# Token table of both routings from three fp16 one-hot operations with the blocks innermost; turned context ahead of masks in cross attention

### What is the reference?

```python
# cross attention, twice (16 heads of 16 features)
scores = einsum('bhqd,bhkd->bhqk', q, k) / sqrt(16)
ctx = einsum('bhqk,bhkd->bhqd', softmax(scores), v)      # "context" below
x = layernorm(x + (ctx @ Wo + bo))
# layer 0 routing: every token goes to its 4 best of 8 experts
topk_weights, topk_indices = top_k(softmax(x @ router_w), 4)
# layer 1 routing: every expert takes its 512 best tokens, a token keeps one expert
_, top_idx = top_k(softmax(xt @ Wg).T, 512)
```

### Which lines change?

The one-hot matrices are stored with the eight blocks of a group innermost (`[P, size, GROUP]` in place of `[P, GROUP, size]`). `low`, `high`, the counting numbers (copied once per routing by ScalarE into `numbers`, each repeated eight times) and the token numbers are fp16. A group is three `tensor_tensor` operations: two comparisons and a multiplication of the low one-hots by the token numbers, in place of one comparison and eight small `tensor_scalar`. TensorE reads both operands of the table's matmuls with a step of eight elements. Five of the weight pieces move from between the groups to the stretch after the slot counts. In cross attention ScalarE copies the turned context of pair p-1 before the first two masked copies of q for pair p+1, not after them.

```diff
@@ -982,10 +982,10 @@
                 if more:
                     k_hi(p + 1, 1 - u)
                 exp(p, 1)
-                if more:
-                    split_q(p + 1, 1 - u, (0, 1))
                 if before:
                     ctxT_hi(p - 1)
+                if more:
+                    split_q(p + 1, 1 - u, (0, 1))
                 exp(p, 2)
                 if more:
                     split_q(p + 1, 1 - u, (2, 3))
@@ -1322,27 +1322,39 @@
         self.routed, self.count = routed, routed.k * NB
         columns = routed.columns
         self.whole, self.digit = sb("slot_whole", [P, self.count], U32), sb("slot_digit", [P, self.count], U32)
-        self.low, self.high = sb("slot_low", [P, self.count]), sb("slot_high", [P, self.count])
+        self.low, self.high = (sb(n, [P, self.count], F16) for n in ("slot_low", "slot_high"))
+        self.numbers, self.token_value = sb("numbers", [P, max(P, columns), GROUP], F16), sb("token_value", [P, NB], F16)
+        self.numbers_ready, self.low_marked = sem("numbers_ready"), sem("low_marked")
 
 
         def hot(name, size, buffer=None):
             if buffer is None:
-                return sb(name, [P, GROUP, size], F16)[:]
-            return buffer[:, 0:GROUP * size].rearrange("p (g c) -> p g c", g=GROUP)
+                return sb(name, [P, size, GROUP], F16)[:]
+            return buffer[:, 0:GROUP * size].rearrange("p (c g) -> p c g", g=GROUP)
 
         spent = [buffer[:].rearrange("p b e o -> p (b e o)") for buffer in spent]
         one, two = (spent[0], spent[0][:, GROUP * P:]) if spent else (None, None)
         self.hot_low = [hot("hot_low0", P, one), hot("hot_low1", P, two)]
         self.hot_high = [hot("hot_high0", columns, spent[1] if spent else None), hot("hot_high1", columns)]
-        self.value, self.upper, self.empty = (sb(n, [P, columns]) for n in ("value_at", "upper_half", "empty"))
+        if spent:
+            rest = spent[1][:, GROUP * columns:(GROUP + 6) * columns].bitcast(F32)
+            self.value, self.upper, self.empty = (rest[:, n * columns:(n + 1) * columns] for n in range(3))
+        else:
+            self.value, self.upper, self.empty = (sb(n, [P, columns]) for n in ("value_at", "upper_half", "empty"))
         self.TABLE = ps("TABLE", [P, columns])
         self.hot_ready, self.hot_used = sem("hot_ready"), sem("hot_used")
+
+    def scalar(self, act, mem):
+        size = max(P, self.routed.columns)
+        act.activation(self.token_value[:], mem.token_value, ACT.Copy)
+        act.activation(self.numbers[:], mem.counting[:, 0:size].unsqueeze(2).to_broadcast([P, size, GROUP]), ACT.Copy)\
+            .then_inc(self.numbers_ready, 1)
 
     def tensor(self, pe, between=lambda g: None):
         for g in range(self.count // GROUP):
             pe.wait_ge(self.hot_ready, g + 1)
             for i in range(GROUP):
-                last = pe.matmul(self.TABLE[:], self.hot_low[g % 2][:, i, :], self.hot_high[g % 2][:, i, :],
+                last = pe.matmul(self.TABLE[:], self.hot_low[g % 2][:, :, i], self.hot_high[g % 2][:, :, i],
                                  start=(g == 0 and i == 0), stop=(g == self.count // GROUP - 1 and i == GROUP - 1))
             last.then_inc(self.hot_used, 1)
             between(g)
@@ -1354,17 +1366,20 @@
         dve.tensor_copy(self.low[:], self.digit[:])
         link(dve.tensor_scalar(self.whole[:], self.whole[:], 7, None, ALU.logical_shift_right))
         link(dve.tensor_copy(self.high[:], self.whole[:]))
+        dve.wait_ge(self.numbers_ready, 1)
         for g in range(self.count // GROUP):
             after(dve, self.hot_used, g - 1)
-            dve.tensor_tensor(self.hot_low[g % 2], mem.counting[:, 0:P].unsqueeze(1).to_broadcast([P, GROUP, P]),
-                              self.low[:, GROUP * g:GROUP * (g + 1)].unsqueeze(2).to_broadcast([P, GROUP, P]),
-                              ALU.is_equal)
-            for i in range(GROUP):
-                n = GROUP * g + i
-                last = dve.tensor_scalar(self.hot_high[g % 2][:, i, :], mem.counting[:, 0:columns],
-                                         self.high[:, n:n + 1], mem.token_value[:, n % NB:n % NB + 1],
-                                         ALU.is_equal, ALU.mult)
-            last.then_inc(self.hot_ready, 1)
+            mine = slice(GROUP * g, GROUP * (g + 1))
+            dve.tensor_tensor(self.hot_low[g % 2], self.numbers[:, 0:P, :],
+                              self.low[:, mine].unsqueeze(1).to_broadcast([P, P, GROUP]),
+                              ALU.is_equal).then_inc(self.low_marked, 1)
+            dve.tensor_tensor(self.hot_high[g % 2], self.numbers[:, 0:columns, :],
+                              self.high[:, mine].unsqueeze(1).to_broadcast([P, columns, GROUP]), ALU.is_equal)
+            dve.wait_ge(self.low_marked, g + 1)
+            at = GROUP * g % NB
+            dve.tensor_tensor(self.hot_low[g % 2], self.hot_low[g % 2],
+                              self.token_value[:, at:at + GROUP].unsqueeze(1).to_broadcast([P, P, GROUP]),
+                              ALU.mult).then_inc(self.hot_ready, 1)
         dve.wait_ge(self.hot_used, self.count // GROUP)
         link(dve.tensor_copy(self.value[:], self.TABLE[:]))
         dve.tensor_scalar(self.upper[:], self.value[:], 0.0, None, ALU.is_gt)
@@ -1561,14 +1576,20 @@
 
     def tensor(pe, piece):
         pieces = 4 * (E - LATE)
-        first = 8
+        first, middle = 8, 13
         for n in range(first):
             piece(n)
         pe.wait_ge(chosen_done, 1)
         count_rows(pe, mem, chosen, BEFORE, TILES).then_inc(counted, 1)
+        for n in range(first, middle):
+            piece(n)
         groups = table.count // GROUP
-        share = [first + (pieces - first) * g // groups for g in range(groups + 1)]
+        share = [middle + (pieces - middle) * g // groups for g in range(groups + 1)]
         table.tensor(pe, lambda g: [piece(n) for n in range(share[g], share[g + 1])])
+
+    def scalar(act):
+        soft.scalar(act)
+        table.scalar(act, mem)
 
     def vector(dve):
         link = chained(dve, chain)
@@ -1594,7 +1615,7 @@
             numbers.slots(dve, link, marks[:], k)
         table.vector(dve, link, mem, numbers.slot)
 
-    return {"tensor": tensor, "scalar": soft.scalar, "vector": vector}
+    return {"tensor": tensor, "scalar": scalar, "vector": vector}
 
 
 BITS = 30
```

More of the change, by code:

```diff
@@ L984, in step @@
                 exp(p, 1)
+                if before:
+                    ctxT_hi(p - 1)
                 if more:
                     split_q(p + 1, 1 - u, (0, 1))
-                if before:
-                    ctxT_hi(p - 1)
                 exp(p, 2)
```

### What did one profiled run look like?

How to read it: one execution, slowest core, us unless ns; L and a number is a source line. 1 busy time by engine, 2 the same in 40 slices (tenths; PEclk the granted TensorE clock), 3 DMA queues, 4 the chain that set the end, 5 groups by cost and what they waited for, 6 DMA issues and landing times. The chain is left out here.

```text
span 2463.0 us, 61114 instructions
## 1 busy us (share of the span) xinstructions
PE 1970.0 (80%) x21420; PEld 1596.1 (65%) x21421; DVE 1512.1 (61%) x2852; ACT 1316.7 (53%) x2225; POOL 1264.4 (51%) x1236
## 2 busy tenths in 40 slices
PE   5877776899855799999999999947959899701696
PEld 3555544667632579999999998936846676501585
DVE  5999984777739543434434434356847777576665
ACT  4666645788733544444444444425647878520354
POOL 4777754666610345545545545432236666450585
PEclk8999977999968899999999999968979999855798
DMA  2111101010044423223223233230010000170221
GB/s 75 40 39 38 38 22 48 28 34 26 22 146 162 144 42 51 48 48 52 46 49 52 46 50 50 44 79 29 34 56 27 27 26 30 45 245 4 58 79 37
DMA packets 111920, 136.30 MB, mean 55 GB/s; under 512 B 11644, under 2 KB 100351, under 8 KB 111808
## 3 DMA queue, kind: packets, MB, share of 16 engines
q0 software_dynamic: 31680, 48.25, 10.7%
q1 hardware_dynamic: 71328, 77.33, 9.6%
q10 hardware_dynamic: 8800, 9.18, 1.1%
HBM read 77.56 MB, written 42.21 MB: 49 GB/s over the span
## 5 line engine op out<-in xcount | busy, mean ns | idle before, releaser
L1818 POOL DMA_INDIRECT x_kept<-L_y,L_token x142 | 252.9, 1781 | 366.5 <-DVE L_gate L1940 209.2
L255 PE MATMUL L_HB<-L_xT_hi,L_up_hi 128*128 128x256 f16 x1320 | 362.5, 275 | 6.2 <-DVE L_xT_lo L1928 6.0
L255 PE MATMUL L_YB<-L_down_hi,L_hT_hi 128*128 x1320 | 359.9, 273 | 6.3 <-DVE L_r L1959 5.1
L256 PE MATMUL L_HB<-L_xT_lo,L_up_hi 128*128 128x256 f16 x1320 | 362.4, 275 | 0.0
L257 PE MATMUL L_HB<-L_xT_hi,L_up_lo 128*128 128x256 f16 x1320 | 362.2, 274 | 0.0
L257 PE MATMUL L_YB<-L_down_hi,L_hT_lo 128*128 x1320 | 359.8, 273 | 0.0
L256 PE MATMUL L_YB<-L_down_lo,L_hT_hi 128*128 x1320 | 359.8, 273 | 0.0
L1934 DVE TENSOR_TENSOR L_hT_lo<-L_h,L_hT_hi 128x512 f16<-128x512 f32 x330 | 226.4, 691 | 205.4 <-ACT L_hT_hi L1895 205.4
L1788 POOL DMA_INDIRECT L_rows<-gated_rows,L_token x188 | 189.5, 1008 | 251.5 <-POOLq L100 111.2
L1885 ACT ACTIVATE L_xT_hi<-L_XB 128x512 f16<-128x512 f32 x94 | 55.8, 594 | 414.0 <-PE L_XB L1837 413.9
L1894 ACT ACTIVATE L_h<-L_HB 128x512 f32<-128x512 f32 x330 | 197.0, 597 | 117.0 <-PE L_HB L257 102.9
(11 more groups left out here) (467 smaller groups left out, 6078.5 us busy)
## 6 DMA issues: line engine op xcount, KB each, us to landing
gated_rows<-L_x ACTq DMA_DIRECT2D x2, 4224.0 KB, 18.4
x_kept<-L_x SPq DMA_DIRECT2D x2, 4096.0 KB
r_raw<-in_L_ffn_W SPq DMA_DIRECT2D x16, 512.0 KB
r_raw<-in_L_ffn_up_w SPq DMA_DIRECT2D x10, 512.0 KB
r_raw<-in_L_ffn_down_w SPq DMA_DIRECT2D x10, 512.0 KB
ga_xt<-in_xT SPq DMA_DIRECT2D x16, 256.0 KB, 2.8
ga_xb<-in_x SPq DMA_DIRECT2D x16, 256.0 KB, 2.7
L_x<-ga_xn SPq DMA_DIRECT2D x16, 256.0 KB, 2.5
```

The source lines that it names most:

```text
L255: pe.matmul(out, s_hi, m_hi, start=start, stop=False)
L256: pe.matmul(out, s_hi, m_lo, start=False, stop=False)
L1818: pool.indirect_dma_start(x_rows, token(s, t), y[s % RING][:, t, :], None, compute_op=ALU.add).then_inc(added, 16)
```

### How long did it take before?

| | before |
|---|---|
| time, median of 3 | 2465.62 us |
| span of the profiled execution | 2463.0 us |
| PE busy | 1970.0 us (80%) |
| DVE busy | 1512.1 us (61%) |
| ACT busy | 1316.7 us (53%) |
| POOL busy | 1264.4 us (51%) |
| first cross attention, 550 to 600 us | PE 45.70, DVE 38.53, ACT 41.54, POOL 32.10 us busy of 50, granted clock 1.00 |
| first routing's table, 770 to 800 us | PE 21.83, DVE 30.00, ACT 15.54 us busy of 30, granted clock 1.00 |
| second routing's table, 2284 to 2296 us | PE 1.95, DVE 11.42 us busy of 12, granted clock 0.50 |

### What happened to the run time?

The edit saved 1.2% of the run time.

| | before | after |
|---|---|---|
| time, median of 4 runs each | 2467.54 us | 2436.32 us (2432.96 to 2439.51) |
| span of the profiled execution | 2463.0 us | 2432.7 us |

The ratio is 0.9875 (95% interval 0.9853 to 0.9896): the kernel is about 31 us faster, the way that was forecast, but the forecast was 2418 us, a gain of 48 us. The time after lies inside the stated range of 2400 to 2446 us.

What follows compares the result with a forecast made beforehand. VectorE was taken to bound both routings' table stretches, and TensorE, busy over nine tenths of the time, cross attention. First routing 16, second routing 5, cross attention 26: 2465.6 - 16 - 5 - 26 = about 2418 us, range 2400 to 2446.

Steps and rivals of the forecast that it cites:

- Cross attention gives 26 us: Cross attention, two layers: VectorE free about 1.3 us sooner, TensorE's 1.04 us wait gone; up to 29 us, 26 taken.
- Three fp16 operations take VectorE about 1.9 us a group: First routing's table: 0.64 + 0.70 + 0.64 = 1.98 us, about 1.9 with overlap; sixteen groups give back about 21 us.
- The second routing gives 5 us: Second routing's table: a group on VectorE takes 1.5 us in place of 2.84; four groups save 5 us.
- TensorE needs 26 us for 16 groups and seven pieces: First routing: groups of 0.67 us and pieces of some 2.2 us keep TensorE under VectorE's 31 us.
- The allowance of 5 us: First routing: 5 us allowed for strided reads taking longer, leaving 16 of about 21 us gained.
- The strongest way to the other side: First routing's table 79 us against 52 from slow TensorE reads, cross attention's gain eaten: about 2487 us; slower 0.03.
- If VectorE's fp16 rate fails: Both routings: with broadcast operands they stay as they are, and cross attention alone gives about 2440 us; no separate chance.
- The move of five weight pieces: First routing's table: after the move TensorE has seven pieces of some 2.2 us beside its 16 groups.

### Why was the prediction right in its direction and 18 us off in size?

The main cause of the measured 31 us is cross attention, not the routings. With ScalarE's copy of the turned context put ahead of two masked copies and nothing else changed, the kernel took 2442.0 us against 2465.6 us, 23.6 us less. The second routing adds some 4 us and the first routing nothing. The main cause of the missing 18 us is TensorE's read of the new one-hot matrices: with a step of eight fp16 elements between the columns of the moving operand, eight matmuls of 142 columns take 2.2 us and not 0.67. With only that operand stored contiguously again the kernel took 2427.7 us, with only the weights stored contiguously 2440.3 us; the changed kernel took 2436.3 us.

- *Cross attention gives 26 us, because a wait of 1.04 us of TensorE goes in each pair.* This held. The stretches became 13.3 and 12.8 us shorter, 0.95 us in each of 14 pairs. TensorE was busy for 45.7 of 50 us there and this was its largest wait; VectorE's wait for the turned context went from 2.06 to 0.84 us and TensorE's from 1.04 us to none. Nothing new came up on ScalarE, whose operations in that place still follow one another without a gap.
- *Three fp16 operations take VectorE about 1.9 us a group, not 3.24.* This held: 1.87 us. The forecast took the rate of one all-fp16 addition (1.22 us for 2048 elements), and comparisons with an operand broadcast over the outer dimension ran at the same rate, 0.69 us for 1024 elements. The page "VectorE: DVE Perf Modes" of the Trainium skill, section "What auto-detection actually checks", says that the engine takes two elements at a time if every tensor is 16-bit with step 1 or -1; the trace agrees (0.69 us all in fp16, 1.21 us with fp32 operands), also where the broadcast dimension is not the innermost.
- *The second routing gives 5 us.* This held: 4.3 us. VectorE sets its pace, a group comes every 1.47 us in place of 2.84, and TensorE's slower 0.90 us a group (before 0.49) hides under it.
- *TensorE needs 26 us for 16 groups and seven pieces in the first routing and stays under VectorE's 31; 5 us are set aside for reads with a step.* This is the step that failed. TensorE's work ran from 745.1 to 798.2 us, 53 us without a gap: 16 groups at about 2.07 us are 33 us, and seven pieces at about 2.8 us are 20 us. The forecast had 0.67 us and 2.2 us. The allowance of 5 us should have been about 22 us for the groups alone (16 x (2.07 - 0.67)), and the pieces came out longer because several began at the lower of the two clocks, 1.2 GHz (1.89 us for two fp32 matmuls at a granted clock of 0.50 from 751.6 to 753.3 us, not 1.02; over 743 to 800 us the clock is 0.85). Why the clock fell in the middle of work was not tried. VectorE, done with a group in 1.87 us, waited for TensorE's buffers up to 3.6 us at a time. The stretch stayed at 99.4 us against 99.65, where 16 us had been forecast.
- *The strongest way to the other side: reads with a step several times slower, 79 us for the table.* Its mechanism was the true one for the first routing, but a group cost 2.1 us and not 4, so it took the gain of this stretch back (53 us against 52) and no more, and cross attention lost nothing.
- *If VectorE's fp16 rate fails, the routings stay as they are and the kernel takes about 2440 us.* The rate did not fail, but the first routing stayed as it was all the same, for TensorE's reads. That 2436 us still lies in the stated range of 2400 to 2446 us owes something to luck: the range was wide enough for a first routing that gains nothing, for whatever reason.
- *The move of five weight pieces.* The forecast counted it right as room for TensorE, but not how much hangs on it: with the five pieces put back between the groups the kernel took 2445.7 us, and the first routing 110.6 us, 11 us more than in the kernel before.

### What carries over to other kernels?

A layout that lets VectorE run at its 16-bit rate has to be priced at its reader too: here VectorE saved 1.37 us a group (3.24 to 1.87) and TensorE's pace lost about 1.5 us (0.51 to 2.03). If only one operand of a matmul can be contiguous, make it the moving one: the kernel that did so was the fastest of those measured, 2427.7 us. A step in the weights cost nothing with 142 columns, where their loads ran under the matmuls, but with 46 columns it took eight matmuls from 0.49 to 0.69 us. And where an engine at nine tenths of its time has one regular wait left, follow it back two engines: exchanging two lines of ScalarE gave more than all three new VectorE operations.

### What did the runs show of the hardware that was not expected?

- Pace of fp16 matmuls of 142 columns by the step of the moving operand: 64 ns contiguous (at the full clock), 126 ns at 8 bytes, 254 ns at 16 bytes, that is 0.45, 0.89 and 1.8 ns a column. The last two are alike where the granted clock is 0.50 and where it is 1.00 (0.69 us for four matmuls at 8 bytes, 2.21 to 2.27 us for eight at 16 bytes), while eight contiguous ones go from 1.13 to 0.67 us.
- The page "SBUF — State Buffer" of the Trainium skill, section "Specifications (TRN2)", says that reads want at least two hits in each line of 16 bytes for full bandwidth, and pay for each crossing to a new one. For 16 bytes, one element a line, the runs agree that there is a price, 4 times here. For 8 bytes, two elements a line, they differ from its first half: the matmul still took 2.0 times as long as a contiguous one at the full clock. The measurement decides.
- Weight loads with a step of 16 bytes took 144 ns, not 98. With 142 columns that did not show in the pace of the matmuls (0.68 us for eight); with 46 columns, at a granted clock of 0.50, it did: eight took 0.69 us in place of 0.49 with only the weights stepped, 0.83 with only the moving operand stepped, and 0.90 with both.
